# Inverse roots of the heads' norms by one quartic in nine separate calls, and a new order of calls on VectorE and ScalarE

### What is the reference?

```python
x = x + linear_attention(layernorm(x))
x = x + stack(layernorm(x))
x = x + gated_window_attention(layernorm(x))
x = x + stack(layernorm(x))

def stack(x):
    for i in range(6):
        x = attn_layer(shift_tokens(x), Wqkv[i], q_scale[i], k_scale[i], Wo[i]) + x
        x = ffn_layer(shift_tokens(x), ...) + x

def attn_layer(x, Wqkv, qs, ksc, Wo):     # 256 tokens, 16 heads of 64
    q, k, v = split(x @ Wqkv)
    q = q / max(norm(q), 1e-12) * qs      # the changed roots: 1 / norm of each head
    k = k / max(norm(k), 1e-12) * ksc
    q, k = rotary(q, scale), rotary(k, 1 / scale)
    sim = q @ k.T * 8                     # windows of 32, each with the one before
    return softmax(masked(sim)) @ v @ Wo

def ffn_layer(x, g, bln, W1, b1, W2, b2):
    a, gate = split(((x - mean) / sqrt(var + 1e-5) * g + bln) @ W1 + b1)
    return a * gelu(gate) @ W2 + b2
```

### What was edited?

The roots used a Newton step and a cubic step (ten calls with the clamp and the first guess); they now use one polynomial of the fourth degree (nine calls), whose constant factor is taken out of the rotary tables. The nine are separate calls of the list, and other VectorE calls stand between some of them. The loop is cut at another place and has one step more; on TensorE and GpSimd the order around the loop stays as it was. On ScalarE and VectorE it changes too: on ScalarE the second copy of v stands before the first gelu, the last drain between the first two gelus, the first drain before the squares of the LayerNorm, and the squares of chunk 3 behind the first output; on VectorE turned 1 and turned 2 stand further ahead.

```diff
--- before.py
+++ after.py
@@ -48,7 +48,7 @@
 FFN_UNITS = [n for n in ALL_UNITS if is_ffn(n)]
 
 
-STEPS = range(UNITS + 2)
+STEPS = range(UNITS + 3)
 
 
 def ffn_unit(n):
@@ -80,7 +80,12 @@
 ROOT_BY = -256.0 / 3.0
 NEWTON_LESS, CUBIC_LESS, CUBIC_MORE = 3.0, 40.0 / 3.0, 80.0
 
-LN_STEPS, QK_STEPS = 6, 10
+
+
+
+QK_ROOT_BY = 3.6488199433015676
+QUARTIC = (-5.145508540303612, 10.804835347675473, -11.99754891588518, 8.987042049548803)
+LN_STEPS, QK_STEPS = 6, 9
 BOTH_STEPS = 8
 
 
@@ -607,6 +612,18 @@
                         (norm_var, norm_spread)[i - 1](("n2", m))
 
             for step in STEPS:
+                project_v(step - 1, 1)
+                mid_spread(step - 2)
+                scores(step - 1, 0)
+                ffn_hidden(step - 2, 1)
+                transpose_qk(step - 1, 3)
+                ffn_hidden(step - 2, 0)
+                scores_mask(step - 1, 1)
+                scores(step - 1, 1)
+                ffn_out(step - 2)
+                between_stacks(step - 2, 0)
+                between_stacks(step - 2, 1)
+                between_stacks(step - 2, 2)
                 between_stacks(step - 2, 3)
                 between_stacks(step - 2, 4)
                 project_qk(step, 0)
@@ -625,18 +642,6 @@
                 mid_var(step - 1)
                 scores_mask(step, 0)
                 transpose_qk(step, 2)
-                project_v(step, 1)
-                mid_spread(step - 1)
-                scores(step, 0)
-                ffn_hidden(step - 1, 1)
-                transpose_qk(step, 3)
-                ffn_hidden(step - 1, 0)
-                scores_mask(step, 1)
-                scores(step, 1)
-                ffn_out(step - 1)
-                between_stacks(step - 1, 0)
-                between_stacks(step - 1, 1)
-                between_stacks(step - 1, 2)
 
         @block.scalar
         def _(act):
@@ -784,35 +789,35 @@
                     square_centred(("n2", m))
 
             for step in STEPS:
-                take_v(step - 1, 1)
+                between_stacks(step - 2, 0)
+                exps(step - 1, 1)
                 between_stacks(step - 2, 1)
-                exps(step - 1, 1)
                 take_squares(step, 0)
                 take_squares(step, 1)
                 place_before(step - 1, 0)
                 take_qk(step, 0)
+                take_qk(step, 1)
+                take_qk(step, 2)
+                place_before(step - 1, 1)
                 take_squares(step, 2)
-                take_qk(step, 1)
-                place_before(step - 1, 1)
-                take_qk(step, 2)
+                outputs(step - 1, 0)
+                take_qk(step, 3)
                 take_squares(step, 3)
-                outputs(step - 1, 0)
-                between_stacks(step - 2, 2)
                 outputs(step - 1, 1)
                 set_mid(step - 1)
+                between_stacks(step - 2, 2)
+                drain_qk(step, 0)
                 mid_squares(step - 1)
-                take_qk(step, 3)
-                drain_qk(step, 0)
                 drain_qk(step, 1)
                 drain_qk(step, 2)
                 take_v(step, 0)
+                take_v(step, 1)
                 gelu(step - 1, 0)
+                drain_qk(step, 3)
                 gelu(step - 1, 1)
-                drain_qk(step, 3)
                 gelu(step - 1, 2)
                 exps(step, 0)
                 set_next(step - 1)
-                between_stacks(step - 1, 0)
 
         @block.vector
         def _(dve):
@@ -828,6 +833,9 @@
 
             def cubic_end(p, y):
                 return dve.scalar_tensor_tensor(out=y, in0=p, scalar=CUBIC_MORE, in1=y, op0=ALU.add, op1=ALU.mult)
+
+            def horner(p, c, by, to):
+                return dve.scalar_tensor_tensor(out=to, in0=p, scalar=c, in1=by, op0=ALU.add, op1=ALU.mult)
 
             def both_roots(k):
 
@@ -931,38 +939,37 @@
                                   ALU.add).then_inc(summed, 1)
 
             @for_units(FFN_UNITS)
-            def qk_root(n, g):
+            def qk_root(n, g, i):
 
                 r = ffn_unit(n)
-                at, steps = QK_STEPS * r, rn_steps[g]
+                steps = rn_steps[g]
                 x, gg, t = rn_x[g], rn_g[g], rn_t[g]
                 y, u = rn[:, H * g:H * (g + 1)], rn_u[:, H * g:H * (g + 1)]
-                dve.wait_ge(summed, 4 * r + 2 * g + 2)
-
-                wait(dve, rot_done, 4 * (r - 1) + 2 * g + 2)
-                if g == 0:
-                    wait(dve, tp_drained, TP * n)
+                if i == 0:
+                    dve.wait_ge(summed, 4 * r + 2 * g + 2)
+                    if g == 0:
+                        wait(dve, tp_drained, TP * n)
+                    else:
+                        wait(dve, exped, 2 * n - 1)
+                    dve.tensor_scalar(x, ssq[:, H * g:H * (g + 1)], 1e-24, None, ALU.max).then_inc(steps, 1)
+                    return
+                dve.wait_ge(steps, QK_STEPS * r + i)
+                if i == 1:
+
+                    wait(dve, rot_done, 4 * (r - 1) + 2 * g + 2)
+                    guess(x, y).then_inc(steps, 1)
+                elif i == 2:
+                    dve.tensor_tensor(gg, x, y, ALU.mult).then_inc(steps, 1)
+                elif i == 3:
+                    dve.tensor_tensor(t, gg, y, ALU.mult).then_inc(steps, 1)
+                elif i == 4:
+                    dve.tensor_scalar(u, t, QUARTIC[0], None, ALU.add).then_inc(steps, 1)
+                elif i == 5:
+                    dve.tensor_tensor(u, u, t, ALU.mult).then_inc(steps, 1)
+                elif i < 8:
+                    horner(u, QUARTIC[i - 5], t, (u, gg)[i - 6]).then_inc(steps, 1)
                 else:
-                    wait(dve, exped, 2 * n - 1)
-                dve.tensor_scalar(x, ssq[:, H * g:H * (g + 1)], 1e-24, None, ALU.max).then_inc(steps, 1)
-                dve.wait_ge(steps, at + 1)
-                guess(x, y).then_inc(steps, 1)
-                dve.wait_ge(steps, at + 2)
-                dve.tensor_tensor(gg, x, y, ALU.mult).then_inc(steps, 1)
-                dve.wait_ge(steps, at + 3)
-                dve.tensor_tensor(t, gg, y, ALU.mult).then_inc(steps, 1)
-                dve.wait_ge(steps, at + 4)
-                newton(t, y).then_inc(steps, 1)
-                dve.wait_ge(steps, at + 5)
-                dve.tensor_tensor(gg, x, y, ALU.mult).then_inc(steps, 1)
-                dve.wait_ge(steps, at + 6)
-                dve.tensor_tensor(t, gg, y, ALU.mult).then_inc(steps, 1)
-                dve.wait_ge(steps, at + 7)
-                dve.tensor_scalar(u, t, CUBIC_LESS, None, ALU.subtract).then_inc(steps, 1)
-                dve.wait_ge(steps, at + 8)
-                dve.tensor_tensor(gg, u, t, ALU.mult).then_inc(steps, 1)
-                dve.wait_ge(steps, at + 9)
-                cubic_end(gg, y).then_inc(steps, 1)
+                    horner(gg, QUARTIC[3], y, y).then_inc(steps, 1)
 
             @for_units(FFN_UNITS)
             def turn(n, j):
@@ -1123,21 +1130,53 @@
                         norm_scale_shifted(("n2", m), m % TILES)
 
             for step in STEPS:
+                ffn_offset(step - 2)
+                scores_max(step - 1, 0)
+                scores_less_max(step - 1, 0)
+                ffn_gated(step - 2, 0)
+                ffn_gated(step - 2, 1)
+                ffn_gated(step - 2, 2)
+                scores_max(step - 1, 1)
+                scores_less_max(step - 1, 1)
+                between_stacks(step - 2, 0)
+                between_stacks(step - 2, 2)
+                between_stacks(step - 3, 7)
+                between_stacks(step - 2, 1)
+                weight_sums(step - 1, 0)
+                between_stacks(step - 2, 3)
+                invert_sums(step - 1, 0)
                 weight_sums(step - 1, 1)
+                between_stacks(step - 2, 4)
                 invert_sums(step - 1, 1)
-                between_stacks(step - 2, 5)
                 transpose_weights(step - 1, 0)
                 turn(step, 0)
+                between_stacks(step - 2, 5)
+                transpose_weights(step - 1, 1)
                 sum_squares(step, 0)
-                transpose_weights(step - 1, 1)
+                turn(step, 1)
                 sum_squares(step, 1)
+                qk_root(step, 0, 0)
+                qk_root(step, 0, 1)
+                qk_root(step, 0, 2)
+                qk_root(step, 0, 3)
                 between_stacks(step - 2, 6)
-                turn(step, 1)
-                qk_root(step, 0)
+                qk_root(step, 0, 4)
+                qk_root(step, 0, 5)
+                qk_root(step, 0, 6)
                 sum_squares(step, 2)
+                qk_root(step, 0, 7)
+                qk_root(step, 0, 8)
                 sum_squares(step, 3)
+                qk_root(step, 1, 0)
                 turn(step, 2)
-                qk_root(step, 1)
+                qk_root(step, 1, 1)
+                qk_root(step, 1, 2)
+                qk_root(step, 1, 3)
```

(49 more changed lines are left out.)

### What did one profiled run look like?

One profiled execution on the slowest core, in us unless ns is written; L12 is line 12 of the kernel. 1 busy time (PEld: TensorE's weight loads), 2 busy tenths in 40 slices (PEclk: granted clock), 3 DMA queues, 4 the chain that ended last, 5 costly groups with the idle time before them and its releaser, 6 DMA issues.

```text
span 665.4 us, 14285 instructions; the slowest of 8 cores (657.9 to 665.4 us)
## 1 busy us (share of the span) xinstructions
PE 541.4 (81%) x5020; PEld 367.9 (55%) x5020; DVE 489.4 (74%) x1323; ACT 431.6 (65%) x852; POOL 368.4 (55%) x471
## 2 busy tenths in 40 slices
PE   4687898889878978986957878988988798789866
PEld 3434565556556755654735535755655565557555
DVE  2368788878888888795253788787788878888852
ACT  1035876776787768764645657668767876787672
POOL 7156458546755775582030855665576558556730
PEclk9978999898999999997969989889999998999887
DMA  8401022031111220220201111220220312100000
GB/s 260 172 1 62 4 70 92 1 97 64 32 68 64 65 97 1 65 64 1 97 1 64 47 53 63 65 97 1 89 73 1 97 65 65 35 0 2 1 5 4
DMA packets 6118, 36.76 MB, mean 55 GB/s; under 512 B 672, under 2 KB 928, under 8 KB 2592
## 3 DMA queue, kind: packets, MB, share of 16 engines
q1 hardware_dynamic: 6048, 35.86, 16.4%
HBM read 35.73 MB, written 0.13 MB: 54 GB/s over the span
## 4 chain that ended last, share of the span: by engine, by line
PE 55%; DVE 26%; issue 9%; ACT 7%; POOL 2%; DMA 1%; DVEq 0%; ACTq 0%; POOLq 0%
PE sc L462 8%; DVE turned L975 8%; PE pj L410 7%; PE tp L436 6%; PE pj L423 5%; PE mm L515 5%; DVE ssq L930 4%; PE mm L541 3%; PE mm L529 3%; PE pv L529 2%; PE mm L364 2%; DVE sums L998 2%; PE pv L492 2%; PE sc L492 2%; DVE prT L1020 2%
## 5 line engine op out<-in xcount | busy, mean ns | idle before, releaser
L1188 POOL TENSOR_TENSOR pr<-pr,rs 128x512 f32<-128x512 f32 x52 | 54.0, 1042 | 217.3 <-DVE rs L1012 217.3
L410 PE MATMUL pj<-attn_w,x_in 128*128 128x512 f32 x192 | 112.8, 693 | 67.1 <-DVE turned L975 46.5
L1214 POOL TENSOR_TENSOR rot<-turned 128x512 f32<-128x512 f32 x96 | 121.0, 1270 | 25.5 <-DVE turned L975 22.0
L975 DVE TENSOR_TENSOR turned<-pj,tabs 128x1024 f32<-128x1024 f32 x96 | 116.2, 1210 | 4.0 <-ACT sq L673 4.0
L1223 POOL TENSOR_TENSOR rot<-rot,rn 128x512 f32<-128x512 f32 x96 | 99.0, 1042 | 18.5 <-DVE rn L830 14.2
L673 ACT ACTIVATE sq<-pj 128x512 f32<-128x512 f32 x96 | 57.2, 597 | 75.0 <-PE pj L410 66.9
L410 PEld LDWEIGHTS pj<-attn_w,x_in 128*128 128x128 f32 x192 | 33.6, 207 | 111.9 <-DVE turned L975 73.8
L1201 POOL COPY dense<-prT 32x256 f32<-32x256 f32 x208 | 81.8, 393 | 12.8 <-DVE prT L1020 2.1
L716 ACT ACTIVATE dense<-prT 32x256 f32<-32x256 f32 x156 | 64.5, 414 | 7.6 <-DVE prT L1020 5.5
L696 ACT ACTIVATE kT<-tp 64x512 f32<-64x512 f32 x104 | 61.2, 589 | 7.0 <-PE tp L436 5.7
L930 DVE TENSOR_REDUCE ssq<-sq 128x8 f32<-128x512 f32 x96 | 62.7, 667 | 3.9 <-ACT sq L673 3.8
(11 more groups left out here) (159 smaller groups left out, 990.6 us busy)
## 6 DMA issues: line engine op xcount, KB each, us to landing
attn_w<-attn_w SPq DMA_DIRECT2D x26, 1024.0 KB, 5.5
ffn_w<-ffn_w SPq DMA_DIRECT2D x12, 533.0 KB, 3.7
late_sb<-late SPq DMA_DIRECT2D x1, 1547.5 KB, 9.0
early_sb<-early SPq DMA_DIRECT2D x1, 321.0 KB, 3.5
out<-out_sb SPq DMA_DIRECT2D x2, 64.0 KB, 1.5
```

The source lines that it names most:

```text
L410: pe.matmul(pj[j % 2][:, :], x, w_qk(layer)[:, j * 512:(j + 1) * 512], start=True, stop=True).then_inc(pj_filled, 1)
L975: dve.tensor_tensor(turned[:, j, :, :].rearrange("p k (h c) -> p k h c", c=DH), by_head(pj[j % 2][:, :]).unsqueeze(1).to_broadcast([128, 2 ...
L1214: pool.tensor_tensor(dst, by_cos, by_sin[:, :, ::-1, :], ALU.add).then_inc(added, 1)
```

### What were the times without the change?

| | |
|---|---|
| median of 3 runs | 670.44 us |
| profiled execution, its own time | 667.29 us |
| its span (slowest core, core 2) | 665.4 us |
| spans of the cores | 657.9 to 665.4 us |
| mean granted clock, the two dies | 0.950, 0.952 |
| PE busy | 541.4 us (81%) |
| DVE busy | 489.4 us (74%) |
| ACT busy | 431.6 us (65%) |
| POOL busy | 368.4 us (55%) |
| chain that ended last | PE 55%, DVE 26%, issue 9%, ACT 7%, POOL 2% |
| second FFN product in two units that follow each other | starts at 211.42 and 233.83 us |

### What did the forecast say?

Bound by a loop over units running through several engines in turn, none full. Of 0.42 + 0.3 + 0.1 us perhaps 0.45 us a unit reaches the end, 11 us over 24 units: 659 us, range 648 to 672 us.

### What happened to the run time?

Faster: a run takes 3.9% less time than it did.

The changed kernel takes 642.50 us against 670.38 us on the same chip; the ratio is 0.961 (95% interval 0.957 to 0.965). Ratios and their intervals here are those of the fast executions; of the four of the kernel before, one took 706.29 us with one die at a lower clock and is not in them.

The account below looks back on a forecast made before the run.

Parts of the forecast that it names:

- two root steps fewer: VectorE, one step of each root removed: 0.42 us a unit, with rn for queries earlier by that.
- an earlier product with the rotary tables: VectorE, turned 1 ahead of a sum of squares: about 0.6 us earlier, fourth projection starts sooner, counted at 0.1 us.
- the copy of v's second half: ScalarE, 0.60 us call moved from ahead of the second exponential: worth up to 0.6 us a unit, counted at 0.3.
- the cut of the sum: Whole loop: of 0.42 + 0.3 + 0.1 us perhaps 0.45 us a unit reaches the end, each gain meeting another engine.
- The step of 0.21 us: VectorE, roots: steps lie 0.21 us apart, so two fewer give 0.42 us a unit.
- the earlier time of the queries' roots: VectorE to GpSimd: rn for queries comes 0.42 us earlier; GpSimd had waited 0.58 us for it.
- What was feared: ScalarE: first exponential and LayerNorm pushed 0.3 us each a unit, about 677 us; slower by over 2%: 0.03.
- The first key drain: ScalarE, moved ahead of the LayerNorm's squares: drains end about 0.4 us earlier, squares 0.6 us later, net 0.

### Why was the prediction right in direction and too small in size?

The prediction said 659 us from 670 us: 0.42 us a unit from two root steps fewer, 0.3 us from a copy on ScalarE moved out of the way of the second exponential, 0.1 us from an earlier product with the rotary tables, cut to 0.45 us a unit because each gain would meet another engine. Measured: 642.5 us.

**The main cause is the copy of v's second half.** It stood on ScalarE between the new input of the unit and the second exponential, and VectorE waited 0.85 us for that exponential with TensorE behind it. With the copy moved ahead of the gelus the wait is 0.37 us. The changed kernel with this copy alone put back took 656.2 us, 13.7 us more, half of the 27.9 us (it was measured apart from the changed kernel; its core 2 had 7.9 us of longer ordinary units and 7.1 us of units at a low clock). The kernel before with the copy alone moved took 656.5 us, against 664.3 us on its chip. The prediction counted 0.3 us a unit for the copy; it was worth 0.27 us in the old order, 0.40 us in the new one, and the clock besides, which it did not count.

**The step that failed outright: TensorE's clock was left out of the sum.** The wait of 1.80 us for the first product with the tables left TensorE nearly empty (0.42 us busy in 2 us), and in some units the granted clock then fell to 0.50, from 2.4 to 1.2 GHz, for some 3 us. Such a unit took 23.2 to 23.9 us where its like took 22.25 or 22.41 us; the slowest core had seven, worth 8.4 us. The page before showed it: its line of granted clocks has eights within the stacks (slices 8, 10, 26, 27 and 34 of 40), where the changed kernel's has only nines, and the spans of the cores ran from 657.9 to 665.4 us. Before and after:

```profile
PEclk9978999898999999997969989889999998999887
PEclk9988999999999999997969889999999999999977
```

Moving the copy shortened the wait to 1.31 us and all the long units went. In every kernel run here with a wait of 1.3 us (the changed one, the one with the copy alone moved, the one with the old ten-step roots, the one with the product with the tables put back) there was no long unit; in every one with a wait of 1.8 us and nothing in it (the kernel before, the nine-step roots alone, the copy put back) there were some. With two extra products put into the wait of the kernel before, and nothing else changed, the long units went and the time fell from 668.0 to 659.4 us (ratio 0.988, 0.984 to 0.992). The Trainium skill ("TensorE: Matmul & The Clock Gate", "Part 1: The HAM clock gate") says that a monitor watches how busy TensorE is and gates its clock between 1.2 and 2.4 GHz; the trace agrees, with 1.00 and 0.50.

**The second failure: the cut of the sum.** The terms were 0.42, 0.3 and 0.1 us, 0.82 us together, and I let 0.45 us reach the end. In ordinary units 0.78 us did. Taken back singly in the new order, the copy is worth 0.40 us a unit, the two root steps 0.23 us and the earlier product with the tables 0.12 us, 0.75 us together, nearly the whole. That is no proof that they simply add up: put singly into the old order, the copy gave 0.27 us and the root steps nothing. They help one another, where the prediction had them in each other's way.

**The roots.** The step of 0.21 us was right, and so was the earlier time of the queries' roots: in the old order the product that uses them started 0.46 us sooner for two steps fewer. But it counts only where VectorE is the path. The nine-step roots alone in the old order changed nothing that shows (ratio 0.998, 0.996 to 1.000; units of 22.41 and 22.25 us as before), since TensorE came to the transpose behind that product only when the product was ready with the old roots as well. In the new order the old ten steps cost 5.0 us (647.5 us): 0.46 us in every second unit, nothing in the others. The Trainium skill ("VectorE: DVE Perf Modes", "Rules for kernel authors") tells one to cut the number of chained VectorE operations rather than the semaphores between them. The trace agrees as far as VectorE goes, where one step less in each of the two roots freed some 0.27 us a unit; whether the shorter chain is seen at the end was decided by the order.

**The product with the tables.** Counted at 0.1 us, measured at 0.12 us a unit: put back behind the sums of squares it cost 3.4 us. Of nearly 0.6 us by which it comes sooner, most is held up behind it, as the prediction had it.

**What was feared and did not come.** The copy was to push the first exponential. That does start later, 0.27 us into a unit instead of 0.08 us. But the copy of the new input behind it starts at 0.97 us in both kernels: before, ScalarE waited 0.29 us for TensorE there, and that slack took the delay. What the copy did push, in the old order, is the first gelu: with the copy alone moved it started 0.46 us after the last transposes of the heads instead of 0.21 us, and the last drain of queries after it. In the changed kernel it is 0.20 us again.

**Not settled.** The first key drain now stands ahead of the squares of the LayerNorm, and the prediction gave that nothing. In every second unit of the trace ScalarE waits 0.64 us for the third transpose before its query drain, where it had come to that drain straight from the key drains, so this move may be what lets TensorE and the roots gain there. The last query drain now stands behind the first of the gelus instead of the second, and the prediction priced that neither; it may be why the copy costs nothing before the gelus in the changed kernel. Neither move was tried by itself, and the three parts that were put back singly come to 22.1 of the 27.9 us.

### What carries over to other kernels?

Before a saved wait is priced, look at the granted clock unit by unit: a period that is longer in a few units, and in other units on other cores of one program, may be the clock. Here it hung on TensorE's emptiest stretch, and shortening that by 0.5 us removed it whole. A gain on an engine is worth what the next engine in line still waits for, so price the change of order first and the saved operations in that new order. On an in-order engine, ask of each call which stands directly ahead of one that others wait for whether it could stand where the engine idles or where slack follows.

### What did the runs show of the hardware?

The clock fell in some units and not in others with the same work. The same program left seven long units on core 2 and two on core 6 within one execution, with the same 1.80 us wait in all units; most of the difference of their spans, 665.4 and 657.9 us, follows from that. It isn't plain chance either: five of the eight cores had the same three long units, and the long one shown below was long on six of the eight. What decides it these runs do not show. Here is core 6 of the kernel before; its first five units are ordinary, and the sixth is long (the fifth and the sixth are shown):

```profile
164.13:186.56 22.43, 19.35 (x211) 13.65 (x209) 18.78 (x51) 17.29 (x35) 14.33 (x18) 1.00 0.14 49
186.56:209.77 23.21, 20.00 (x178) 13.08 (x176) 18.94 (x51) 16.43 (x33) 14.35 (x18) 0.93 0.22 70
```

This is probably also why the kernel before wandered from 663.7 to 670.4 us in 21 of its 24 executions, while the changed one stayed within 642.0 to 643.0 us in four executions; no run tests it. And two products of work that nobody needs made a kernel 8.6 us faster, which I had not expected to see at a TensorE that is already 81% busy.
